# Graph layers on eight cores: where the small matmuls of the graph phases stand in TensorE's order

### Which function is being tuned?

```python
h = relu(layernorm(x)); x = x + gnn(h, adj)      # L0, two sublayers
h = relu(layernorm(x)); x = x + att1(h, adj)     # L1, 12 heads, masked
h = relu(layernorm(x)); x = x + gcn(h, adj)      # L2, two sublayers
h = relu(layernorm(x)); x = x + att3(h, adj)     # L3, 12 heads, adj as bias

# one gnn sublayer
u = (h @ (h @ Wl.T).T) / temper on the upper side, (h @ (h @ Wr.T).T) / temper on the lower
e = exp(u) * adj
h = relu(layer_norm((e / e.sum(2)) @ (h @ Wlin.T + b)) * a + b2)

# one gcn sublayer
a = softmax(h @ h.T / temper) * adj;  attn = a / a.sum(-1)
ctx = (attn * upper) @ (h @ wl.T + bl) + diag(attn) * (h @ ws.T + bs) + (attn * lower) @ (h @ wr.T + br)
h = relu(layernorm(ctx) * g + beta)
```

### Which lines change?

In gnn TensorE makes all six turned projections of F first, and the mixing of g then stands next to the transposes of X. ScalarE scales the context after the turned tiles are taken, and VectorE adds to x one group later. In gcn TensorE makes the scores of F between the two parts of the mixing of g, and the projections follow; VectorE's list has the scores' maximum and the first gather ahead of the first keep, and the second gather ahead of the second.

```diff
-            def n_rest(F, j0):
-                for j in range(j0, 2 * C):
-                    project(F, j)
+            def n_rest(F):
                 turn_all(F)
                 project(F, 2 * C)
                 n_score(F)
                 project(F, 2 * C + 1)
 
             def gnn(g, F, X):                  # TensorE
-                project(F, 0)
-                project(F, 1)
+                for j in range(2 * C):
+                    project(F, j)
                 n_mix(g)
-                n_rest(F, 2)
+                n_rest(F)
...
             def gcn(g, F, X):                  # TensorE
                 c_mix(g, 0)
+                c_score(F)
+                c_mix(g, 1)
                 project(F, 0)
-                c_mix(g, 1)
                 project(F, 1)
-                c_score(F)
                 project(F, 2)
                 project(F, 3)
                 turn_all(F)
...
             turn_all(Group(-1))
-            n_rest(Group(0), 0)
+            for j in range(2 * C):
+                project(Group(0), j)
+            n_rest(Group(0))
...
                 n_keep(F, 2, 3)                # ScalarE, gnn
-                scaled(g, 0, 1)
                 n_keep(F, 4, 5)
                 turned(F)
+                scaled(g, 0, 1)
                 split_w_hi(g.i)
                 n_exps(F)
...
             def gnn(g, F, X):                  # VectorE
                 stats_of(X)
                 shift_of(X)
+                add_x(g + -1)
                 n_context(g)
                 n_scale(g)
                 split_h(F, 0, 1, 2)
                 n_nat(F, 0)
                 n_scores(F)
                 n_nat(F, 1)
-                add_x(g)
...
             def gcn(g, F, X):                  # VectorE
+                c_top(F)
+                c_gather(g, 0)
                 c_nat(F, 0)
                 stats_of(X)
+                c_gather(g, 1)
+                shift_of(X)
                 c_nat(F, 1)
-                c_top(F)
-                c_gather(g, 0)
-                shift_of(X)
-                c_gather(g, 1)
                 c_nat(F, 2)
                 c_variance(g)
...
             def to_att(g, F, X):               # VectorE
                 stats_of(X)
                 shift_of(X)
+                if g.kind == "gnn":
+                    add_x(g + -1)
                 a_bias(F)
```

### Where does the old version spend its time?

One profiled execution on the slowest core, in us unless ns is written; L12 is line 12 of the kernel. 1 busy time (PEld: TensorE's weight loads), 2 busy tenths in 40 slices (PEclk: granted clock), 3 DMA queues, 4 the chain that ended last, 5 costly groups with the idle time before them and its releaser, 6 DMA issues.

```text
span 404.5 us, 9468 instructions; the slowest of 8 cores (395.8 to 404.5 us)
## 1 busy us (share of the span) xinstructions
PE 368.3 (91%) x3734; PEld 328.4 (81%) x3734; DVE 271.4 (67%) x673; ACT 175.8 (43%) x410; POOL 167.0 (41%) x167
## 2 busy tenths in 40 slices
PE   3789999999997999998999999998978779999975
PEld 3778988999896999897977888887766768898965
DVE  1654542438767578759666865688898697969594
ACT  4227536554553273472714624451542425252321
POOL 2102542155773537456223423036637455354340
PEclk9699999999997899999999999999999698999999
DMA  6899710202021001011001021002000000101002
GB/s 191 146 191 226 202 60 3 58 2 61 0 60 60 2 0 62 2 60 59 3 2 43 17 61 58 2 2 60 2 0 2 0 2 2 41 2 41 2 2 79
DMA packets 16588, 18.90 MB, mean 47 GB/s; under 512 B 4896, under 2 KB 16544, under 8 KB 16544
## 3 DMA queue, kind: packets, MB, share of 16 engines
q1 hardware_dynamic: 16544, 18.30, 17.1%
HBM read 16.72 MB, written 1.57 MB: 45 GB/s over the span
## 4 chain that ended last, share of the span: by engine, by line
PE 33%; POOL 12%; DVE 12%; issue 8%; ACT 6%; DVEq 0%; POOLq 0%; ACTq 0%
PE psum L635 16%; PE psum L632 5%; DVE v_x L1214 3%; POOL y L473 3%; POOL w_lo L435 3%; POOL y L471 3%; POOL s_sb L481 3%; PE psum L700 2%; PE psum L768 2%; PE psum L602 2%; DVE s_sb L1244 2%; PE psum L736 2%; ACT p_T L990 1%; PE psum L751 1%; PE psum L712 1%
## 5 line engine op out<-in xcount | busy, mean ns | idle before, releaser
L635 PE MATMUL psum<-w_hi,h_hi 128*128 128x384 f32 x240 | 87.9, 366 | 4.8 <-DVE turned_or_lin L1351 3.0
L632 PE MATMUL psum<-h_hi,w_hi 128*128 128x256 f32 x288 | 86.7, 301 | 4.2 <-DVE h_lo L1135 3.5
L632 PE MATMUL psum<-h_lo,w_hi 128*128 128x256 f32 x288 | 83.9, 291 | 0.0
L632 PE MATMUL psum<-h_hi,w_lo 128*128 128x256 f32 x288 | 83.8, 291 | 0.0
L635 PE MATMUL psum<-w_lo,h_hi 128*128 128x384 f32 x240 | 81.4, 339 | 0.0
L635 PE MATMUL psum<-w_hi,h_lo 128*128 128x384 f32 x240 | 81.4, 339 | 0.0
L632 PEld LDWEIGHTS psum<-h_hi,w_hi 128*128 128x128 f32 x288 | 57.5, 200 | 11.3 <-issue 6.8
L635 PEld LDWEIGHTS psum<-w_hi,h_hi 128*128 128x128 f32 x240 | 45.7, 191 | 17.1 <-issue 7.8
L632 PEld LDWEIGHTS psum<-h_lo,w_hi 128*128 128x128 f32 x288 | 57.7, 200 | 0.0
L632 PEld LDWEIGHTS psum<-h_hi,w_lo 128*128 128x128 f32 x288 | 57.6, 200 | 0.0
L435 POOL TENSOR_TENSOR w_lo<-w_raw,w_hi 128x1152 fp32r<-128x1152 f32 x16 | 43.4, 2712 | 10.2 <-ACT w_hi L912 10.2
(11 more groups left out here) (125 smaller groups left out, 695.5 us busy)
## 6 DMA issues: line engine op xcount, KB each, us to landing
w_raw<-w_all SPq DMA_DIRECT2D x19, 576.0 KB, 4.0
rows_all<-v_all SPq DMA_DIRECT2D x15, 192.0 KB, 8.0
out<-x_all SPq DMA_DIRECT2D x8, 192.0 KB, 1.9
x_all<-x_in SPq DMA_DIRECT2D x3, 384.0 KB, 10.0
x_all<-x_in SPq DMA_DIRECT2D x2, 192.0 KB, 2.7
adjq<-adj_q SPq DMA_DIRECT2D x1, 256.0 KB, 9.0
adjt<-adj_t SPq DMA_DIRECT2D x1, 256.0 KB, 11.5
adj_n<-adj SPq DMA_DIRECT2D x1, 256.0 KB, 6.6
```

The costliest lines, as they stand in the source:

```text
L632: mm = nc.tensor.matmul(dst, w[:, s_, c, o * P:(o + 1) * P], h[:, c, 0:GT], start=(k == 0), stop=(k == 3 * C - 1))
L635: mm = nc.tensor.matmul(dst, h[:, c, row:row + P], w[:, s_, c], start=(k == 0), stop=(k == 3 * C - 1))
```

### How long did it take before?

| | |
|---|---|
| time of the kernel, median of 3 runs | 404.18 us (403.52 to 405.05) |
| the profiled execution: span of its slowest core, core 7 | 404.5 us |
| spans of the 8 cores in it | 395.8 to 404.5 us |
| granted TensorE clock, mean of core 7 | 0.970 |
| TensorE matmuls busy | 368.3 us (91%) |
| TensorE weight loads busy | 328.4 us (81%) |
| VectorE busy | 271.4 us (67%) |
| ScalarE busy | 175.8 us (43%) |
| GpSimd busy | 167.0 us (41%) |

### What was expected?

TensorE was taken to set the pace in the graph phases. Savings from fewer islands and added VectorE delays summed to +3.1 us, of which 2.6 was taken: 406.8 us, 8 times in 10 between 401.8 and 409.5 us.

### Did it help?

Run time went up by 0.86%.

The changed kernel takes 407.64 us (median of 6 runs, 405.03 to 408.87), the kernel before 403.51 us (403.17 to 405.05). The ratio is 1.0086 with a 95% interval of 1.0057 to 1.0115 (the two medians alone give 1.0102): slower by about one per cent.

A forecast was written before the change was run, and what follows sets the result against it.

The forecast's parts named there:

- The mechanism: gcn: VectorE's scores' maximum and first gather, 1.56 us, now precede the first keep; TensorE's wait grows by 1.6 us.
- gnn groups and the first attention group: Seven gnn groups save about 0.15 us each, 1 us in all; one near attention perhaps gives 0.5 back: -0.5 us.
- three free gcn groups: gcn groups each have one island of small matmuls instead of three, saving 0.5 us each: -1.5 us.
- first two gcn groups, with row statistics: First gcn phase: the two groups with row statistics lose perhaps 0.3 us each: +0.6 us.
- first late group: Second gcn phase: VectorE comes late from the update of x; the grown wait swallows the saving: +1.6 us.
- second late group: Second gcn phase: row statistics and second gather also precede the second keep, about 1.3 us more: +2.9 us.
- later phases (absorbed): After the gcn groups: a later phase may absorb some, so 2.6 us is taken of the +3.1 us sum.
- The saving of the merged islands: TensorE loses 0.25 us per island beyond its work; gcn groups save 0.5 us each, gnn groups about 0.15 us.
- The gnn side: Near attention, one group's row update now precedes the context statistics, perhaps giving 0.5 us back; gnn sums to -0.5 us.

### Why was the prediction right?

The prediction was 406.8 us, slower than before because of VectorE's new order in gcn; the kernel took 407.64 us, ratio 1.0086. The mechanism was right. Three terms of its sum were far off, in both directions, and that the number came out within 1 us is in part luck. The table sets the terms beside what was measured, in us; a group's time is the step from the end of one group's projections to the end of the next one's, the median of the 8 cores of a profiled execution. A late group is one of the two in the second gcn phase in which VectorE comes late from its update of x; a free group is one of the three gcn groups with neither that nor row statistics.

| part | predicted | measured |
|---|---|---|
| gnn groups and the first attention group | -0.5 | -2.1 |
| three free gcn groups | -1.5 | -1.35 |
| first two gcn groups, with row statistics | +0.6 | +0.8 |
| first late group | +1.6 | +3.0 |
| second late group | +2.9 | +1.3 |
| later phases (absorbed) | -0.5 | -0.8 at the return to attention, +1.1 at the end |
| start, which varies from run to run | none | +0.3 |
| whole, median core | +2.6 | +2.3 |

**The main cause, as measured.** In gcn VectorE takes the maximum of the scores and the first gather before its first keep, which empties the bank of the first projection. In the second gcn phase VectorE comes late, since the update of x lasts 2.99 us there. TensorE, which had waited for this bank already, then waits 3.21 us in one piece at the third projection, and the two late groups took 18.34 and 18.41 us instead of 15.34 and 17.08 us: 4.3 us. With only VectorE's order in gcn put back, and all else changed, they took 15.36 and 17.07 us, and the kernel 402.25 us, ratio 0.989 to the kernel before. The prediction said that the keep would come 1.6 us later; it started 1.55 us after VectorE came free.

**The saving of the merged islands: right in gcn, too large in gnn.** The prediction gave each gcn group 0.5 us for two islands of small matmuls less; the three free groups gave 0.45 us each (13.72 to 13.27 us). It gave each gnn group 0.15 us; they gave 0.03 us (12.92 to 12.89 us). That the mixing stays an island of its own next to the transposes may be why; no run tested it.

**The first late group: +1.6 us predicted, +3.0 us measured.** The missing part is the granted clock. Behind the wait of 3.21 us it stood at 0.50, 1.2 GHz, and the stream's step went from 0.17 to 0.32 us. The core whose clock held took 16.85 us for this group, +1.5 us, which is the size predicted. The Trainium skill says on its page "TensorE: Matmul & The Clock Gate", section "What's actually happening", that the default state of the clock is throttled and that activity releases it; the rows agree, 0.50 behind a stretch with 0.18 us of work in 3.30 and 1.00 ahead of it.

**The second late group: +2.9 us predicted, +1.3 us measured.** The delays themselves were sized rightly, and the step failed in its sum: it added them to the group's time as if TensorE had not waited further down. Core 1 kept a clock of 1.00 through this group in both kernels. TensorE's waits in it, before:

```profile
PE psum L635 <- DVE turned_or_lin L1351: 1.4, 1, 1.4
PE psum L602 <- ACT z_sb L922: 1.1, 1, 1.1
```

and after:

```profile
PE psum L635 <- DVE turned_or_lin L1351: 4.6, 2, 3.2
```

The second of these two waits, at the fourth projection:

```profile
293.71 0.41 PE L635 MATMUL psum<-w_hi,h_hi 128*128 128x384 f32 x1 [1.33 <-DVE turned_or_lin L1351]
```

The waits for the keeps grew by 3.2 us, but the 1.1 us at the transposes are gone, and the merged islands give their 0.45 us here too: a wait that comes earlier in a group pays for one that would have come later. On six cores the clock fell behind the wait of 3.2 us. Five of them took 18.4 to 18.6 us, no more than the two whose clock held, as the second wait, 1.33 us on those two, is then absent; the sixth stood at half clock for twice as long and took 19.47 us. Both late groups together were forecast at 4.5 us and measured at 4.3 us; that these agree is luck.

**The first groups with row statistics: +0.3 us each predicted, +0.4 us measured** (14.11 to 14.51 and 13.85 to 14.24 us).

**The gnn side: the step that was wrong.** The prediction feared that the update of x, now ahead of the context statistics, would cost 0.5 us near the attention phase, and made -0.5 us of the gnn half. Measured were about -2.1 us: six groups -0.2 us, the last gnn group +0.2 us, the first attention group -2.2 us (16.36 to 14.18 us). The prediction saw what the update would now delay and not what it had delayed: the row statistics, and through them the transposes, for which TensorE waited 2.7 us before and 1.6 us after. With the update moved alone, and nothing else changed, this wait was 0.5 us, the first attention group took 12.91 us and the kernel 400.41 us, ratio 0.9902. A part of the 2.2 us is the clock again: in the kernel before, the clock of six cores fell near 125 us, behind the wait of the transposes, and they took 16.3 us or more for this group; the other two took 15.0 us; in the changed kernel none fell there. So about 0.85 us of the gain are there with the clock held, and the rest varies with how many cores fall.

**What stays open.** On the median core of the profiled executions the change adds 2.3 us (399.7 to 402.0 us), on the slowest core 4.1 us by the medians of the runs. The second figure is the less certain one: the kernel before, measured again beside the experiments, took 405.67 us once and 403.78 us once, against 403.51 us here. Late clock drops add to the loss: from the last group to the end the median core took 22.71 us instead of 21.61 us, and five of eight cores fell to 1.2 GHz near 386 us, where none did before. The longest step between two matmuls in that stretch is 2.1 us in both kernels. Five cores fell there too with the gcn part of the change alone, and two or three with the gnn part alone and with VectorE's old order. Which cores fall there, and whether the longer late groups have to do with it, was not settled.

### What carries over to other kernels?

Before TensorE's order is made denser, ask which engine empties its banks, and at what moment that engine comes free. Work that is put ahead of the emptying is paid where this engine is already the one waited for (3.0 and 1.3 us in the two late groups); where it has slack, the denser order wins (0.45 us in each free group). Don't add the delays of one group up before you have looked for the wait further down that they replace. A step moved out of the way is worth the step that stood behind it, so read both sides of a move. Where a wait of TensorE grows, price the half clock that may follow it too, and the wait behind it that may hide this price.

### What did the runs show of the hardware?

An update of x on VectorE, two inputs of 128x384 and one output, took 2.99 us while GpSimd ran its 2.7 us subtraction of the weights, and 0.63 us where that instruction was cut to 16 of 384 columns, in both kernels. The Trainium skill's page "GPSIMD Engine Reference", section "1. Specifications", says that GpSimd shares its SBUF interfaces with VectorE and names instructions with two SBUF inputs among those that contend; the pair of runs agrees, 2.99 us against 0.63 us.

In the first late group all eight cores waited 3.2 us, and the granted clock fell on seven of them; in the same place none fell behind the wait of 1.5 us of the kernel before, nor behind 1.8 us with VectorE's old order. This was worth 1.5 us in one group. In the next group all eight cores fell behind a wait of 1.8 us with VectorE's old order, and the group took as long as before, 17.07 us, since a later wait of 1.1 us was gone. So the length of the wait alone did not tell here whether the clock would fall, and a fall did not always cost time.
